# Attention layer on eight cores: VectorE's order at the start, range checks, spare work of the last units, transfers of x chunk 0

### What does this kernel compute?

```python
def _layernorm(x, eps=1e-05):
    return (x - mean(x)) / sqrt(var(x) + eps)

# x: (4, 2048, 256), 16 heads of 16; blocked[i, j] = (j <= i) & (j >= i - 16)
n = _layernorm(x)
qkv = einsum('bse,fe->bsf', n, in_proj_weight) + in_proj_bias
q, k, v = split(qkv, 3)                      # each to (b, h, s, 16)
scores = einsum('bhqd,bhkd->bhqk', q / 4, k)
attn = softmax(where(blocked, -inf, scores))
ctx = einsum('bhqk,bhkd->bhqd', attn, v)
x = x + einsum('bse,fe->bsf', ctx, out_proj_weight) + out_proj_bias
h = _layernorm(x) @ ffn_weight @ ffn_aux_weight1 @ ffn_aux_weight2
return x + tanh(h + ffn_bias)
```

### What was edited?

VectorE normalises chunk 1 of x before it copies V of chunk 0. The masks of units 0 and 1 come one unit later. The range reductions leave the place right behind each split and come at units of their own. In the last third the second fold, the output pieces, the turns of x2, the statistics and the reciprocals of the last pass but one get other units. Chunk 0 of x comes in two transfers of two tiles in place of four of one tile. The diff is whole.

```diff
--- before.py
+++ after.py
@@ -140,11 +140,11 @@
     (("out", 1, 0, 1), (81, 82)),
     (("qk", 11), (84, 84, 85, 85, 86, 86)),
     (("fold", 0), (88, 89, 90, 91)),
-    (("fold", 1), (93, 94, 95, 96)),
-    (("out", 0, 1, 0), (110, 111)),
-    (("out", 0, 1, 1), (112, 113)),
-    (("f_turn", 0), (117,) * 4),
-    (("f_turn", 1), (118,) * 4),
+    (("fold", 1), (101, 102, 103, 104)),
+    (("out", 0, 1, 0), (108, 109)),
+    (("out", 0, 1, 1), (110, 111)),
+    (("f_turn", 0), (115, 115, 116, 116)),
+    (("f_turn", 1), (117, 117, 118, 118)),
     (("ffn", 0), (119, 120, 120, 121)),
     (("ffn", 1), (122, 122, 123, 124)),
 )
@@ -154,16 +154,17 @@
 
 
 PASS_SEGMENT = (7, 9, 11)
-SHUFFLE_AT, JOIN_AT, CHECK_AT, INVERT_AT, SCALE_AT = 1, 2, (3, 4), (5, 6, 7, 8), 9
+SHUFFLE_AT, JOIN_AT, CHECK_AT = 1, 2, (3, 4)
+INVERT_AT, SCALE_AT = ((5, 6, 7, 8), (5, 6, 7, 8), (5, 5, 6, 6)), (9, 9, 7)
 
 STATS_AT, NORMALISE_AT = {8: 2, 14: 3}, {10: 2, 18: 3}
 RSQRT_BEHIND = {1: 2, 3: 3}
 WRITE_GUARD_AT = 55
-SPLIT_REST_AT = 19
-FIRST_RANGES_AT = 5
-RANGE_ORDER = [QK_FIRST, 0, 1, *range(QK_FIRST + 1, len(QK_ORDER))]
+SPLIT_REST_AT = 17
+RANGE_AT = {0: 6, 1: 9, **{n: at[-1] + 2 for (kind, n, *_), at in SPARE_WORK if kind == "qk"}}
+RANGE_ORDER = sorted(RANGE_AT, key=lambda n: (RANGE_AT[n], list(RANGE_AT).index(n)))
 ADD_BIAS_AT = {43: (0, 0), 44: (0, 1), 66: (1, 0), 67: (1, 1)}
-F_STATS_AT, F_NORMALISE_AT, TAIL_JOIN_AT, WORST_AT = 114, 116, 118, 123
+F_STATS_AT, F_NORMALISE_AT, TAIL_JOIN_AT, WORST_AT = 112, 114, 119, 124
 BIAS_SPLIT_AT = 98
 
 
@@ -193,7 +194,7 @@
 
 def masked_at(u):
 
-    return weighed_at(u) - 2 if lag(u) > 2 else weighed_at(u) - 1
+    return weighed_at(u) - (2 if u > 1 and lag(u) > 2 else 1)
 
 
 def segment_of(u):
@@ -442,8 +443,8 @@
             return banks[:, first:first + 2]
 
 
-        x_in = {c: sem(f"x_in{c}") for c in range(1, CHUNKS)}
-        first_tile_in = [sem(f"first_tile_in{t}") for t in range(TPC)]
+        x_in = [sem(f"x_in{c}") for c in range(CHUNKS)]
+        x_rest_in = sem("x_rest_in")
         w_first_in = sem("w_first_in")
         w_rest_in = sem("w_rest_in")
         w_v_in = sem("w_v_in")
@@ -593,8 +594,7 @@
                     sp.dma_start(qs[row:row + 1, hg * PAIRS:(hg + 1) * PAIRS, tokens], guard[e:GROUP:2, tokens]
                                  ).then_inc(guard_in[hg], 16)
 
-            for t in (0, 2):
-                sp.dma_start(xin[:, 0, t], x_tiles[0][:, t]).then_inc(first_tile_in[t], 16)
+            sp.dma_start(xin[:, 0, 0:2], x_tiles[0][:, 0:2]).then_inc(x_in[0], 16)
             w_view = w_qkv_t.rearrange("(h p) n -> p h n", p=P)
             sp.dma_start(w_qkv[:, :, 0:2 * P], w_view[:, :, 0:2 * P]).then_inc(w_first_in, 16)
             sp.wait_ge(guard_row_ready, 1)
@@ -602,8 +602,8 @@
                 row = e * HALF_P + FAST_DOT
                 sp.dma_start(ks[row:row + 1].rearrange("p u (c t) -> p u c t", t=CHUNK),
                              guard_row[:].unsqueeze(1).to_broadcast([HEADS // 2, CHUNKS, CHUNK])).then_inc(guard_keys_in, 16)
-            for t in range(TPC):
-                sp.wait_ge(first_tile_in[t], 16)
+            sp.wait_ge(x_in[0], 16)
+            sp.wait_ge(x_rest_in, 16)
             sp.dma_start(w_qkv[:, :, V_AT:], w_view[:, :, V_AT:]).then_inc(w_v_in, 16)
             sp.dma_start(xin[:, 1], x_tiles[1]).then_inc(x_in[1], 16)
             sp.dma_start(w_qkv[:, :, 2 * P:V_AT], w_view[:, :, 2 * P:V_AT]).then_inc(w_rest_in, 16)
@@ -723,11 +723,10 @@
                 dve.wait_ge(dve_step, next(dve_steps))
 
             def statistics(c):
-                if c:
-                    dve.wait_ge(x_in[c], 16)
+                dve.wait_ge(x_in[c], 16)
                 for t in range(TPC):
-                    if c == 0:
-                        dve.wait_ge(first_tile_in[t], 16)
+                    if c == 0 and t == 2:
+                        dve.wait_ge(x_rest_in, 16)
                     dve.bn_stats(stats[:, t], xin[:, c, t]).then_inc(stats_step, 1)
                 aggregate(c)
 
@@ -862,7 +861,6 @@
                     dve.wait_ge(qk_copied, n + 1)
                     dve.sem_inc(spare_emptied, 1)
                     split(n)
-                    take_range(n)
                 elif kind == "v":
                     c, hg = work[1:]
                     if c == 0 and hg == 0:
@@ -949,10 +947,11 @@
                 if r == CHECK_AT[1]:
                     settled(dve.scalar_tensor_tensor(out=fine[:], in0=inverse[:], scalar=MOST_SUM, in1=fine[:],
                                                      op0=ALU.is_le, op1=ALU.mult))
-                if r in INVERT_AT:
-                    columns = inverse[:, INVERT_AT.index(r) * P:(INVERT_AT.index(r) + 1) * P]
-                    settled(dve.reciprocal(columns, columns))
-                if r == SCALE_AT:
+                for quarter, at in enumerate(INVERT_AT[p]):
+                    if at == r:
+                        columns = inverse[:, quarter * P:(quarter + 1) * P]
+                        settled(dve.reciprocal(columns, columns))
+                if r == SCALE_AT[p]:
                     dve.tensor_tensor(context[:], joined[:], inverse[:], ALU.mult).then_inc(context_done, 1)
                     dve.wait_ge(context_done, p + 1)
 
@@ -1024,8 +1023,8 @@
             dve.wait_ge(query_guard_done, 1)
             take_rows(Q, 1)
             take_rows(K, 1)
+            normalise(1)
             take_spare(("v", 0, 0))
-            normalise(1)
             dve.wait_ge(pool_set, POOL_SET["zeros"])
             write_guard(0)
             dve.wait_ge(pool_set, POOL_SET["allowed"])
@@ -1042,8 +1041,8 @@
                         take_spare(work)
                 for p, g in enumerate(PASS_SEGMENT):
                     scale_pass(p, u - switch(g + 1))
-                if u == FIRST_RANGES_AT:
-                    for n in range(QK_FIRST):
+                for n, at in RANGE_AT.items():
+                    if at == u:
                         take_range(n)
                 if u == SPLIT_REST_AT:
                     for n, columns in enumerate(REST_COLUMNS):
@@ -1201,8 +1200,7 @@
                 act.activation((qs, ks)[which][:, u, 0:CHUNK], perm_banks[which][u], ACT.Identity,
                                bias=key_guard[:] if which == K else query_guard[:, u:u + 1]).then_inc(act_rows, 1)
 
-            for t in (1, 3):
-                act.dma_start(xin[:, 0, t], x_tiles[0][:, t]).then_inc(first_tile_in[t], 16)
+            act.dma_start(xin[:, 0, 2:4], x_tiles[0][:, 2:4]).then_inc(x_rest_in, 16)
             act.dma_start(bias_qk[:], b_qk).then_inc(bias_qk_in, 16)
             act.wait_ge(consts, 3)
             act.activation(exp_primer[:, 0:1], keep["eps"][:, 0:1], ACT.Sqrt)
```

### What did one profiled run look like?

How to read it: one execution, slowest core, us unless ns; L and a number is a source line. 1 busy time by engine, 2 the same in 40 slices (tenths; PEclk the granted TensorE clock), 3 DMA queues, 4 the chain that set the end, 5 groups by cost and what they waited for, 6 DMA issues and landing times.

```text
span 302.8 us, 5327 instructions; the slowest of 8 cores (299.0 to 302.8 us)
## 1 busy us (share of the span) xinstructions
PE 283.5 (94%) x2047; PEld 85.5 (28%) x2047; DVE 164.3 (54%) x363; ACT 258.1 (85%) x293; POOL 19.2 (6%) x70
## 2 busy tenths in 40 slices
PE   8788689989999999999999999999999999999983
PEld 8453123212132311321112332122211122232651
DVE  7899943666442144389569652430079506652371
ACT  3679748989999999999999899999999999878421
POOL 7010020100000010000000000000000001000060
PEclk9999959999999999999999999999999999999998
DMA  6841427012053002201122000011000000000004
GB/s 144 250 114 26 114 70 165 2 35 52 2 121 107 2 0 90 83 7 37 52 87 88 2 0 2 1 37 53 0 2 0 2 0 0 0 2 2 0 6 140
DMA packets 15733, 14.38 MB, mean 47 GB/s; under 512 B 2052, under 2 KB 15696, under 8 KB 15704
## 3 DMA queue, kind: packets, MB, share of 16 engines
q1 hardware_dynamic: 15272, 13.73, 16.7%
q10 hardware_dynamic: 432, 0.26, 0.3%
HBM read 9.70 MB, written 4.19 MB: 46 GB/s over the span
## 4 chain that ended last, share of the span: by engine, by line
PE 73%; ACT 10%; DVE 9%; issue 4%; DMA 2%; POOL 1%; SPq 1%; DVEq 0%; POOLq 0%
PE banks L1379 34%; PE banks L1355 19%; ACT probs L1251 9%; PE banks L1417 4%; PE banks L1431 4%; PE banks L1453 3%; PE banks L1446 2%; PE banks L1459 2%; DMA ks<-k_parts 1%; PE banks L1406 1%; PE banks L1560 1%; DMA k_parts<-parts 1%; DVE probs L911 1%; PE banks L1513 1%; SPq L575 1%
## 5 line engine op out<-in xcount | busy, mean ns | idle before, releaser
L1251 ACT ACTIVATE probs<-banks 128x1024 f32<-128x1024 f32 x256 | 242.2, 1042 | 19.4 <-PE banks L1355 17.0
L1379 PE MATMUL banks<-probs,vs 128*32 128x512 f32 x1024 | 137.1, 610 | 0.3 <-ACT probs L1251 0.3
L1355 PE MATMUL banks<-qs,ks 49*128 49x512 f16 x512 | 81.1, 386 | 6.2 <-DMA ks<-k_parts 3.8
L1355 PEld LDWEIGHTS banks<-qs,ks 49*128 49x128 f16 x512 | 16.3, 94 | 69.7 <-ACT probs L1251 41.7
L1379 PEld LDWEIGHTS banks<-probs,vs 128*32 128x32 f32 x1024 | 20.5, 108 | 52.7 <-ACT probs L1251 28.6
L911 DVE TENSOR_TENSOR probs<-probs,allowed 128x576 f32<-128x576 f32 (+2 forms) x36 | 24.0, 678 | 10.1 <-ACT probs L1251 9.8
L872 DVE SCALAR_TENSOR_TENSOR vs<-banks,bias_v 128x128 f32<-128x128 f32 x32 | 7.0, 282 | 26.7 <-PE banks L1431 26.7
L859 DVE TENSOR_SCALAR qk_f<-banks,bias_qk 128x512 f32<-128x512 f32 x10 | 7.5, 749 | 25.4 <-PE banks L1417 25.4
L1417 PE MATMUL banks<-xt,ws 128*128 128x512 f16 x60 | 17.6, 383 | 0.3 <-issue 0.2
L1431 PEld LDWEIGHTS banks<-ws,xt 128*128 128x128 f16 x192 | 11.3, 100 | 20.5 <-issue 17.5
L1431 PE MATMUL banks<-ws,xt 128*128 128x128 f16 x192 | 15.3, 224 | 0.3 <-issue 0.3
(11 more groups left out here) (177 smaller groups left out, 199.8 us busy)
## 6 DMA issues: line engine op xcount, KB each, us to landing
ks<-k_parts SPq DMA_DIRECT2D x42, 64.0 KB, 2.4
xin<-in_x SPq DMA_DIRECT2D x5, 512.0 KB, 6.3
k_parts<-parts SPq DMA_DIRECT2D x8, 256.0 KB, 2.6
qs<-q_parts SPq DMA_DIRECT2D x18, 64.0 KB, 2.4
q_parts<-parts SPq DMA_DIRECT2D x4, 256.0 KB, 2.8
w_qkv<-in_w_qkv_t SPq DMA_DIRECT2D x3, 256.0 KB, 6.4
out<-xin SPq DMA_DIRECT2D x4, 128.0 KB, 2.6
out<-xin SPq DMA_DIRECT2D x1, 512.0 KB, 3.1
```

What stands on the lines that cost most here:

```text
L1251: act.activation(probs[:, u % RING, 2 * slot:2 * slot + 2].rearrange("p c q -> p (c q)"), score_banks(2 * u + slot).rearrange("p c q -> p ...
L1355: last = pe.matmul(score_banks(slot)[:, e], ks[rows, pair, kb * P:(kb + 1) * P], qs[rows, pair, qc * CHUNK:(qc + 1) * CHUNK], start=True, ...
L1379: last = pe.matmul(banks[32 * c:32 * c + 32, out_bank(g)], vs[:, kb, at:at + 2 * HD], probs[:, u % RING, c], start=begin, stop=end)
```

### How long did it take before?

| | |
|---|---|
| time, median of 3 runs | 304.7 us (304.59 to 340.69) |
| time of the profiled execution | 304.69 us |
| its span, slowest core (core 7) | 302.8 us |
| spans of the eight cores | 299.0 to 302.8 us |
| PE busy | 283.5 us (94%) |
| ACT busy | 258.1 us (85%) |
| DVE busy | 164.3 us (54%) |
| chain of waits: share of PE, ACT, DVE | 73%, 10%, 9% |
| granted TensorE clock, core 7 | 0.986 |

### What did the forecast say?

Bounds: the wait for chunk 1's keys near 39 us and, from unit 88, the slower of TensorE and ScalarE per unit. Front 0, back -1.3 us, shortened to -1.2, gave 303.5 us, 8 times in 10 between 302.2 and 304.9.

### What happened to the run time?

New time over old: 0.997, so close to no change.

| | before | after |
|---|---|---|
| median of 19 runs each, us | 304.55 | 303.59 |
| ratio, 95% interval | | 0.997 (0.9956 to 0.9984) |
| profiled run: spans of the eight cores, us | 299.0 to 302.8 | 297.4 to 301.2 |
| their mean, us | 300.6 | 299.4 |

A forecast was written before the change was run, and what follows sets the result against it.

The forecast's parts named there:

- the late range checks: Front, VectorE's queue: the late range checks follow `qk_f`, the copy of chunk 1's keys; no size was given.
- The start: Front, up to the wait for chunk 1's keys near 39 us: the sum of all effects is 0.
- VectorE's idle time: Front: the turns start at 22.84 us and cannot come sooner, so VectorE may idle some 0.2 us.
- The two transfers of x: Front: the merged transfers of x let the weights come sooner, by an estimated 0.1 to 0.2 us.
- The first term: Last units: the second fold gets room, which saves two pieces at up to 0.32 us each, 0.6 us.
- The second term: Last units: output pieces right behind the fold and the doubled unit 107 cost 0.6 us again.
- The time of a unit with a piece: Last units: 2.17 us once the scores computed ahead are used up, against 1.85 us for a bare unit.
- The turns of x2: Last units: two pieces a unit with a copy between lose the 0.63 us stop and its 0.1 us restart.
- another -0.6 us for the FFN: Start of `ffn`: the turns leave TensorE ahead, which saves two or three pieces there, 0.6 us.
- The way to a slower kernel: Output pieces at 108 to 111 cost 0.32 us each, turns give nothing, masks push key transfer 0.2 us: 305.5 us.
- a forecast of -1.3 us from the last units: Back, from unit 88 on: fold, output pieces, turns of x2 and FFN together sum to -1.3 us.

### Why the prediction came close to the time, and which of its steps failed

The kernel was predicted at 303.5 us and took 303.59 us. The total was nearly exact, its terms were not: two errors of about the same size cancelled, which is luck.

**The main cause of the outcome.** Between units 16 and 88 every core is 1.66 us faster (143.51 to 141.85 us). In the kernel before, a range check of 0.68 us and a weight split of 1.02 us stood in VectorE's queue ahead of the evacuation of a bank that TensorE's turn of x at unit 20 needs, and TensorE stopped for 1.25 us; a smaller stop of the kind stood at unit 28. With the checks moved to later units and the split to unit 17, and nothing else changed, the kernel before took 302.86 us, 0.9943 (0.992 to 0.9966) of its time, and that stage took 141.85 us, the full -1.66 us. With the split alone it took 142.58 us, with the checks alone 142.55 us.

**The step that missed it.** The prediction took the late range checks for work that only "follows" the key copy, worth nothing, and did not price the moved split at all. It looked at the start and at the last units, where the diff is longest, and not at what stands *behind* a moved VectorE instruction at every one of its old places. The trace before had the stop, 1.25 us ahead of TensorE's row at 63.62 us, put down to "issue".

**The start: sum 0.** The sum came out close: the first exponential of unit 8, the first that needs chunk 1's keys, came at 38.95 us before and 39.03 after, mean of the cores. Both of its terms were too small. VectorE's idle time was estimated at 0.2 us; the key copy came 0.51 us later (27.49 to 28.00 us), since the mask of unit 0 no longer fills the time of TensorE's turns (0.44 us of gap). With the old order of V's copies and the masks put back into the changed kernel, the time fell to 302.18 us, and the mean over all eight cores by 0.6 us. The two transfers of x in place of four were to give 0.1 to 0.2 us, by earlier weights. In fact some cores got x up to 2 us later, and the gain came elsewhere: the stretch from the key copy to the first exponential of unit 8, with the store and load of the keys' parts in it, took 10.4 us on average with two transfers and 11.2 with four. With four put back into the changed kernel the time was the same, 303.72 us.

**The second fold and the output pieces: -0.6 and +0.6 us.** The first term failed. The fold was to save two pieces by having room; it cost 1.15 us at its old units and 1.12 at the new ones, because each piece after the first takes 0.35 us in either place. The second term was right in direction and nearly in size: the output pieces behind it cost 0.5 us more, each of their four units 2.16 us, while the doubled unit 107 and the one behind it cost 0.2 us less. Together that is +0.27 us (units 88 to 114: 50.51 to 50.78 us), not 0. The time of a unit with a piece was right, 2.16 us measured and 2.17 forecast; a bare unit takes 1.81 us, not 1.85.

**The turns of x2: -0.7 us and another -0.6 us for the FFN.** This step failed. (The 0.7 is a stop of 0.63 us and 0.1 us of restart, which no row shows.) The forecast was that pieces spread over four units, with a copy between, leave no stop and bring TensorE ahead. In fact units 114 to 127 take 0.27 us more. The copy that frees the bank is queued on VectorE behind the mask of another unit, and VectorE stands idle for 1.6 us ahead of that mask, waiting for ScalarE. So spreading TensorE's pieces did not bring the copy forward: TensorE stood 0.79 us ahead of the second turn and 0.31 us ahead of the FFN, in place of 0.64 us once. With all places of the last units put back the changed kernel took 302.28 us, 0.9938 (0.992 to 0.9956) of before. So a forecast of -1.3 us from the last units stands against +0.6 us, and the 1.66 us that were overlooked fill the hole.

**The way to a slower kernel.** The prediction named one that would give 305.5 us: all four output pieces at their full price, nothing back from the turns, and the key copy pushed by 0.2 us. All three came true (2.16 us in each of the four units, +0.27 us from unit 114 on, 0.51 us), and the time was still 303.59 us, because the 1.66 us between units 16 and 88 stood in no term.

The forecast of "within 2%" and the range of 302.2 to 304.9 us held. Neither supports the mechanism that was argued.

### What carries over to other kernels?

When an instruction moves within an engine's queue, list what stood right behind it at its old place and who waits for that: work that is on nobody's path (a check, a late weight split) can still hold up an evacuation on which TensorE's next bank depends. Spreading TensorE's pieces helps only if the copy that frees the bank comes sooner as well; look at what that copy is queued behind, above all an instruction that itself waits for another engine. And cut both traces into the same stages before believing a total that agrees with the forecast.

### What did the runs show of the hardware?

After the wait for the keys the granted TensorE clock falls on some cores and not on others. Core 0 of the kernel before (busy time and instructions of each engine in each stretch, PEclk the granted clock, then DMA):

```profile
34.00:40.00 6.00, 3.64 (x27) 0.82 (x27) 4.92 (x11) 3.41 (x4) 0.00 (x0) 0.84 0.48 109
40.00:44.00 4.00, 4.00 (x25) 1.21 (x21) 2.62 (x10) 2.03 (x3) 1.75 (x2) 0.50 0.42 99
44.00:48.00 4.00, 4.00 (x37) 1.23 (x31) 0.11 (x1) 2.97 (x4) 0.00 (x0) 0.89 0.57 114
```

Core 0 of the kernel after:

```profile
34.00:40.00 6.00, 3.94 (x33) 0.92 (x32) 5.14 (x11) 3.93 (x5) 0.00 (x0) 1.00 0.37 112
40.00:44.00 4.00, 4.00 (x41) 1.27 (x38) 2.95 (x10) 3.59 (x5) 1.75 (x2) 1.00 0.36 96
44.00:48.00 4.00, 4.00 (x36) 1.24 (x34) 1.58 (x5) 3.96 (x5) 0.00 (x0) 1.00 0.83 277
```

Before, core 0 ran at 0.50, the lower of the two levels (1.2 of 2.4 GHz), through all of 40 to 44 us, after TensorE had been busy for 3.64 of the 6 us up to 40. After, the same core kept 1.00, with TensorE busy for 3.94 us of the 6. Units 8 to 16 then took 18.2 us on the first and 15.6 us on the second. In all eight profiles that stage is 15.6 us on a core that kept full clock, about 17 us with a mean clock of 0.89 between 34 and 50 us, and about 18 us with 0.79. The two slowest cores of before (302.5 and 302.8 us) are its two with 0.79; after has none. Three to six cores of each profiled execution lose clock here, after the wait for the keys. That wait was 2.9 us on average on the 35 cores that lost clock and 2.0 us on the 27 others whose trace shows it, with much overlap: core 0 of before lost clock after 2.36 us, core 5 of before kept it after 2.39. So a core that waits long for its keys often loses another 1.3 to 2.7 us in units 8 to 16.

How often it happens is not shown to be part of the gain. Of the 24 cores profiled with two transfers of x one had the 0.79, of the 40 with four twelve had it, which points at the transfers; but the changed kernel took 303.59 us with two and 303.72 with four, and the checks and the split alone gave the full gain with four.

The Trainium skill, page "TensorE: Matmul & The Clock Gate" (Part 1), says that the throttled clock is the default and that activity releases it, and gives 1.2 GHz for the one state and 2.4 GHz for the other. The rows agree as far as they show it: 0.50 and 1.00 over whole stretches, and values between where a stretch holds both, as the 0.84 of core 0 before.
